# ScalarE makes the one-hots of the weighting loops from distances; VectorE loads its window registers for two groups at once

**Trace summary.** How to read it: one execution, slowest core, us unless ns; L and a number is a source line. 1 busy time by engine, 2 the same in 40 slices (tenths; PEclk the granted TensorE clock), 3 DMA queues, 4 the chain that set the end, 5 groups by cost and what they waited for, 6 DMA issues and landing times.

```text
span 5705.8 us, 66344 instructions
## 1 busy us (share of the span) xinstructions
PE 4132.2 (72%) x18955; PEld 3126.9 (55%) x18955; DVE 3169.2 (56%) x6566; ACT 1182.2 (21%) x3658; POOL 3766.8 (66%) x3065
## 2 busy tenths in 40 slices
PE   4446653555976665488697667679999999977775
PEld 3323332333653333355456444468888888867775
DVE  6567777888156665788813688740001000058887
ACT  1112221001222222111121111133300000045553
POOL 4267778888845777888884677787887400037774
PEclk9765666998996666699997788889999999969998
DMA  5689994664227999466421111259966555436665
GB/s 145 223 283 303 303 289 98 136 137 72 1 46 234 309 309 295 97 139 142 94 16 18 25 30 30 28 111 244 232 157 144 126 153 152 136 121 190 195 188 145
DMA packets 677914, 869.35 MB, mean 152 GB/s; under 512 B 273077, under 2 KB 482020, under 8 KB 677432
## 3 DMA queue, kind: packets, MB, share of 16 engines
q0 software_dynamic: 297488, 385.75, 29.9%
q1 hardware_dynamic: 290098, 429.36, 24.8%
q10 hardware_dynamic: 89974, 49.94, 3.0%
HBM read 645.18 MB, written 219.58 MB: 152 GB/s over the span
## 4 chain that ended last, share of the span: by engine, by line
PE 34%; POOL 20%; DVE 16%; issue 13%; DMA 11%; ACT 3%; DVEq 2%; POOLq 1%; SPq 0%; ACTq 0%
POOL arena L736 20%; PE bank L2117 19%; DVE arena L1143 5%; DVE arena L1258 4%; PE bank L2037 3%; PE bank L2047 3%; PE bank L1847 3%; DMA arena<-KVT,arena 3%; DMA VE<-arena 3%; DMA arena<-YT,arena 2%; DMA ATT<-arena 2%; PE bank L2130 1%; DVEq L438 1%; ACT arena L1773 1%; DVEq L1143 1%
## 5 line engine op out<-in xcount | busy, mean ns | idle before, releaser
L2117 PE MATMUL bank<-arena 128*128 128x256 f32 x5000 | 1103.3, 380 | 7.9 <-DMA arena<-AM 6.4
L736 POOL DMA_INDIRECT arena<-KVT,arena x832 | 821.7, 988 | 361.5 <-issue 244.6
L2117 PEld LDWEIGHTS bank<-arena 128*128 128x128 f32 x5000 | 941.8, 190 | 132.6 <-issue 6.6
L736 POOL DMA_INDIRECT arena<-YT,arena x416 | 447.5, 1076 | 697.9 <-DMA YT<-arena 571.4
L1143 DVE TENSOR_TENSOR arena<-arena,bank 128x273 f32 (+2 forms) x1664 | 716.3, 430 | 240.1 <-DVE arena L1143 203.1
L789 POOL DMA_INDIRECT arena<-ATTR,arena x416 | 654.2, 1573 | 152.0 <-issue 152.0
L773 POOL DMA_INDIRECT ATT<-arena x391 | 667.5, 1707 | 126.6 <-issue 114.5
L759 POOL DMA_INDIRECT sc<-arena x391 | 663.8, 1698 | 126.2 <-issue 115.8
L1943 PE MATMUL bank<-arena 128*128 128x273 f32 x1664 | 451.9, 416 | 281.8 <-DVE arena L1258 279.7
L736 POOL DMA_INDIRECT arena<-X1T,arena x416 | 406.3, 977 | 223.2 <-issue 124.9
L1943 PEld LDWEIGHTS bank<-arena 128*128 128x128 f32 x1664 | 307.5, 195 | 390.4 <-DVE arena L1258 293.3
(11 more groups left out here) (303 smaller groups left out, 6196.2 us busy)
## 6 DMA issues: line engine op xcount, KB each, us to landing
VE<-arena SPq DMA_DIRECT2D x208, 512.0 KB, 5.3
arena<-VE SPq DMA_DIRECT2D x208, 512.0 KB, 3.6
arena<-ATT SPq DMA_DIRECT2D x250, 320.0 KB, 3.3
arena<-AM SPq DMA_DIRECT2D x250, 320.0 KB, 2.9
ATT<-arena POOLq DMA_DIRECT2D x25, 1600.0 KB, 5.8
AM<-arena ACTq DMA_DIRECT2D x125, 192.0 KB, 3.8
AM<-arena ACTq DMA_DIRECT2D x125, 128.0 KB, 3.5
arena<-KVT,arena POOLq DMA_INDIRECT x832, 4.8
```

The lines of the kernel that those rows point to most:

```text
L736: GP.indirect_dma_start(out=ring[:, i % n, k, :], out_offset=None, in_=table, in_offset=bass.IndirectOffsetOnAxis(ap=idx[:, 4 * i + k:4 * ...
L2117: mm = P.matmul(bank[j][:, 0:256], left[:, 128 * j:128 * (j + 1)], right[:, u, :], start=(u == 0), stop=(u == W - 1))
```

**Timings so far.**

| | us |
|---|---|
| median of 3 runs | 5704.99 |
| the profiled execution, its own time | 5706.93 |
| its span in the trace | 5705.8 |
| PE busy in the span | 4132.2 (72%) |
| POOL (GpSimd) busy | 3766.8 (66%) |
| DVE (VectorE) busy | 3169.2 (56%) |
| ACT (ScalarE) busy | 1182.2 (21%) |
| `v0`, from 950 to 1340 us: DVE busy on L1143, L1258 and L1127 | 177.3, 123.0 and 69.1 |
| `v1`, from 2392 to 2785 us: DVE busy on the same lines | 176.0, 120.6 and 67.7 |
| `v1`, the same stretch: ACT busy on L1662 and L1657 | 36.1 and 24.5 |

**Task.**

```python
for l in range(L):                       # L = 2
    xn = _layernorm(h, ln1_g[l], ln1_b[l])
    q = (xn @ wq[l] + bq[l]).reshape(n, H, DH)   # H = 8 heads, DH = 32
    k = (xn @ wk[l] + bk[l]).reshape(n, H, DH)
    v = (xn @ wv[l] + bv[l]).reshape(n, H, DH)
    scores = jnp.einsum('ehd,ehd->eh', q[dst], k[src]) * scale
    m = jax.ops.segment_max(scores, dst, num_segments=n)
    ex = jnp.exp(scores - m[dst])
    z = jax.ops.segment_sum(ex, dst, num_segments=n)
    attn = ex / z[dst]
    agg = jax.ops.segment_sum(attn[:, :, None] * v[src], dst, num_segments=n)
    ...
```

**Modification.** ScalarE now makes the one-hot matrices of `v0` and `v1`, in a function `place`. Four Abs instructions, one for each tile of a group, write the distance of every column number from the edge's place, and one Relu of one minus the distance follows once they have landed. `place` for the next group stands ahead of the copy of the exponentials in ScalarE's order. VectorE's comparison for the one-hot falls away in these two loops, and VectorE loads eight window numbers every second group in place of four every group. TensorE waits for the signal of ScalarE's Relu in place of VectorE's.

```diff
--- before.py
+++ after.py
@@ -168,6 +168,7 @@
     WV4 = [WV[:, j, :].rearrange("p (k f) -> p k f", k=4) for j in range(2)]
     OH = view(o_oh, 3, 512)
     OHT = view(o_oht, 3, 256).bitcast(BF)
+    AWAY = view(o_oht, 512)
     OHB16 = view(o_oh, 3, 512)[:, :, 0:256].bitcast(BF)
     bank = [nc.alloc_psum_tensor(f"bank{i}", [128, 512], F) for i in range(8)]
 
@@ -359,13 +360,15 @@
     root = Signal(nc, "root", qkv0=1, ffn0=1, qkv1=1, ffn1=1, l1=5, a0=5, l3=5, out=5)
     stats_out = Signal(nc, "stats_out", out=5)
     gathered = Ring(nc, GATHERS)
-    onehot = Signal(nc, "onehot", **{k: G for k in EDGE})
+    onehot = Signal(nc, "onehot", **{k: G for k in EDGE if k[0] != "v"})
+    placed = Signal(nc, "placed", v0=G, v1=G)
     onehot_mm = Signal(nc, "onehot_mm", k0=G, k1=G, l1=G)
     onehot_t = Signal(nc, "onehot_t", k0=G, k1=G, l1=G)
     q_edge = Signal(nc, "q_edge", k0=2 * G, k1=2 * G)
     qk = Signal(nc, "qk", k0=T, k1=T)
     scored = Signal(nc, "scored", k0=G, k1=G)
     self_edge = Signal(nc, "self_edge", k0=T, k1=T)
+    apart = Signal(nc, "apart", v0=G, v1=G)
     weighed = Signal(nc, "weighed", v0=G, v1=G, l1=G, l3=G)
     weights_in = Signal(nc, "weights_in", v0=G, v1=G, l1=G, l3=G)
     summed = Signal(nc, "summed", v0=G, v1=G, l1=2 * G, l3=G)
@@ -1128,10 +1131,15 @@
                             loc[:, 4 * i:4 * i + 4].unsqueeze(2).to_broadcast([128, 4, 128]),
                             iota.unsqueeze(1).to_broadcast([128, 4, 128]), ALU.is_equal).then_inc(onehot.sem, 1)
 
-        regs = [V.alloc_register(f"w{j}_dve") for j in range(4)]
+        regs = [V.alloc_register(f"w{j}_dve") for j in range(8)]
 
         def add_to_windows(name, i, width, wi, banks):
-            ws = windows_of(V, regs, wi, i)
+            if name in ("v0", "v1"):
+                if i % 2 == 0:
+                    V.reg_load(regs, wi[0:1, 4 * i:4 * i + 8])
+                ws = [V.snap(r, min_val=0, max_val=W - 1) for r in regs[4 * (i % 2):4 * (i % 2) + 4]]
+            else:
+                ws = windows_of(V, regs[0:4], wi, i)
             for k in range(4):
                 if name == "l1" and k % 2 == 0:
                     V.wait_ge(*summed(name, 2 * i + k // 2 + 1))
@@ -1242,11 +1250,6 @@
             V.memset(ACC, 0.0).then_inc(acc_clear.sem, 1)
             V.wait_ge(*acc_clear(name, 1))
 
-            def v_onehot(i):
-                if i >= 3:
-                    V.wait_ge(*summed(name, i - 2))
-                make_onehot(name, i, OH[:, i % 3, :], locd)
-            v_onehot(0)
             for it in range(G + 1):
                 if it < G:
                     V.wait_ge(*v_read[it % VRING](l * len(range(it % VRING, G, VRING)) + it // VRING + 1))
@@ -1261,8 +1264,6 @@
                                     ALU.mult).then_inc(weighed.sem, 1)
                 if it >= 1:
                     add_to_windows(name, it - 1, 273, wd_i, v_banks(l, it - 1))
-                if it + 1 < G:
-                    v_onehot(it + 1)
             V.wait_ge(*added(name, T))
 
 
@@ -1651,7 +1652,22 @@
             name = f"v{l}"
             S.wait_ge(*acc_clear(name, 1))
             S.wait_ge(*v_kept[4]((l + 1) * len(range(4, G, 5))))
+            def place(i):
+
+                if i >= 3:
+                    S.wait_ge(*summed(name, i - 2))
+                if i:
+                    S.wait_ge(*placed(name, i))
+                for k in range(4):
+                    ins = S.activation(AWAY[:, 128 * k:128 * (k + 1)], iota, ACT.Abs, scale=-1.0,
+                                       bias=locd[:, 4 * i + k:4 * i + k + 1])
+                ins.then_inc(apart.sem, 1)
+                S.wait_ge(*apart(name, i + 1))
+                S.activation(OH[:, i % 3, :], AWAY, ACT.Relu, scale=-1.0, bias=ones[:, 0:1]).then_inc(placed.sem, 1)
+            place(0)
             for i in range(G):
+                if i + 1 < G:
+                    place(i + 1)
                 if i >= 2:
                     S.wait_ge(*summed(name, i - 1))
                 S.activation(WV4[i % 2][:, :, 256:272], SC[:, 4 * i:4 * i + 4, :], ACT.Copy).then_inc(weights_in.sem, 1)
@@ -1934,7 +1950,7 @@
 
         def add_up(name, i, oh, rhs, banks):
 
-            P.wait_ge(*onehot(name, i + 1))
+            P.wait_ge(*placed(name, i + 1))
             for k in range(4):
                 before = 4 * i + k - (6 if name == "v1" else 8)
                 if before >= 0:
```

**Predicted.** Both weighting loops were taken as bound by VectorE, with v1 after the change set by the loop through ScalarE's copy. 150 - 62 - 4 gave about 84 us more: 5788 us, range 5740 to 5840.

**After the run.** New time over old: 1.0396, so slower.

The changed kernel takes 5932.92 us (median of 8 runs, 5923.8 to 5937.18) against 5705.51 us before (8 runs beside it). The ratio is 1.0396, with a 95% interval of 1.0385 to 1.0408: it is 227 us slower.

What follows compares the result with a forecast made beforehand.

Steps and rivals of the forecast that it cites:

- the path named for it: In v1, all of `place` lies on the loop from sums to Silu to copy to sums; a group grows by 1.5 us.
- The gain in the first weighting loop: In v0 VectorE is the bound and ScalarE has room; dropping the one-hot frees 0.60 us a group, about 62 us over 104.
- The register load: In both weighting loops, VectorE's load already hides under the multiply, so loading eight numbers at once should add nothing.
- The cause of the loss: In v1, `place` between Silu and copy delays the copy that TensorE's next sums follow; the copy has 0.57 us of slack.
- The direct price: In v1, four Abs 1.1 to 1.5 us, wait about 0.15, Relu 0.6 to 0.7: about 2.1 us, less slack 1.5 a group.
- 98 such groups cost about 150 us: In v1, 1.5 us more in each of 98 groups; the last six, without a Silu, give back some 4 us.
- The way to the other side: `place` hides in ScalarE's idle time in v1 too; both loops lose 0.60 us a group, 125 us in all; faster 0.08.

**Why the prediction was right in direction and wrong in size.**

The forecast was 5788 us, with a range of 5740 to 5840; the kernel took 5933. Slower was right, and so was the path named for it. The price of that path was about half of the true one: it left out that TensorE's own matmuls would run at the lower clock.

- **The gain in the first weighting loop was right.** The forecast was that VectorE paces the loop, that the one-hot's 0.60 us falls out of each group, and that 104 groups give back about 62 us. A group went from 3.87 to 3.27 us, and the loop became 57 us shorter. With ScalarE's one-hots in this loop alone, the kernel took 5645.8 us, 62 us under before. That this equals the forecast is luck: 57 us of it lie in this loop, and 5 us in the second, mostly in its first groups.
- **The register load was right.** It was forecast to add nothing, as it hides under the multiply. With four numbers loaded every group again, the changed kernel took 5927.7 us against 5932.9, and the first loop took 342.2 us against 341.9.
- **The cause of the loss was right, and is the main cause of the outcome.** In the second loop the Abs and the Relu were put between the Silu and the copy of the exponentials, on the loop in which TensorE's sums of a group wait for the copy, and the Silu waits for work behind the sums. With the copy put ahead of them and nothing else changed, the kernel took 5589.8 us: not 227 us slower than before but 118 us faster.
- **The direct price was right, as two small errors nearly cancel.** It was put at 2.1 us of ScalarE work less 0.57 us of slack, 1.5 us a group. From the Silu to the next sums the time grew from 1.10 to 2.54 us, by 1.44 us. The four Abs took 1.26 us together and the Relu 0.72 us; from the first Abs to the copy it was 1.92 us and not 2.1, mostly because the Relu starts 0.03 us behind the Abs and not 0.15. The slack was 0.47 us and not 0.57, because the sums start 0.10 us behind the copy even where they wait for it. The Trainium skill, "ScalarE: Activation LUTs", "What ACT_TABLE_LOAD costs", puts an activation with a bias column at about 280 ns plus 0.833 ns a column; for 128 columns that is an estimate of 387 ns, and the trace has 390.
- **The step that failed: "98 such groups cost about 150 us".** It let TensorE's own work keep its length. The second loop grew by 283.5 us, because each group lost another 1.51 us from the sums to the Silu: TensorE now idles 2.04 us in a group, its granted clock falls to 0.50 (1.2 GHz) before the sums begin, and their eight matmuls take 3.62 us in place of 2.11. The two parts, 1.44 and 1.51 us, make 2.95 us, and 98 groups of it are 289 us; the last six groups, without a Silu, give some of it back. Added to the forecast, 98 x 1.51 = 148 us more make 5936 us, against 5933 measured; that it comes so near is again in part small errors that cancel, such as the 57 us in place of 62.
- **That it is the clock.** With most of TensorE's wait filled by products that nobody reads, the kernel took 5843.7 us, 89 us less than as changed. In it, stretches at a granted clock of 1.00 took 5.29 us a group and stretches at 0.75 took 6.93 us, with the same matmuls in the same order. The Trainium skill, "TensorE: Matmul & The Clock Gate", Part 1, says that the throttled clock is the default and that activity releases it; the trace agrees, with 0.50 as the sums begin behind the idle time and 1.00 behind them. What in a group brings the clock down is not shown: idle time has a part in it, as filling it gave 89 us back, but in the first loop before the change TensorE idled 1.76 us in each group of 3.87 us at a granted clock of 1.00.
- **The way to the other side** was that the ScalarE work hides in its idle time in the second loop too, for 5580 us. The order forbids it in this change; with the copy put first it came true, at 5589.8 us.

**What to carry to other kernels.**

Work moved to an engine with much idle time is free only where it stands in that engine's order: here ScalarE was busy for 21% of the span, and the same five instructions cost 227 us ahead of a copy that TensorE waits for, and went with a gain of 118 us behind it. Follow the loop of waits through the engine that takes the work, and put the instruction that another engine waits for first. When a change makes TensorE wait in every group of a loop, price its matmuls at both clocks and widen the range to hold both: here the lower clock was half of what the second loop lost, while the first loop, with 1.76 us of waiting in each group of 3.87 us, had run at full clock before the change. The runs do not say beforehand which of the two it will be.

**What the runs showed of the hardware.**

- TensorE's clock fell within single groups: at an idle time of 2.04 us in each group of 6.82 us, the group read above begins its sums at 0.50, is at 1.00 behind them and back at 0.50 from 1.8 us after its last matmul, and the mean stays at 0.75 over 670 us.
- With the idle time cut to 0.84 us by filler products, the same loop ran in turn seven groups with sums of 2.08 us and five with sums of 3.64 to 3.77 us, with the same matmuls in all of them; a stretch of the first kind had a clock of 1.00, one of the second 0.75, and the mean was 0.88 over 570 us. With the copy ahead of the Abs, where TensorE is busy for 324.52 of 340 us, it was 1.00.
- In the first loop before the change TensorE idled 1.76 us in each group of 3.87 us, and its clock was 1.00 over 390 us. So neither the length of a wait nor its return in every group tells by itself that the clock falls.
- Four Abs with a bias column each ran 1.26 to 1.28 us together at 390 ns each, so that each overlaps the next by about 0.1 us.
